# Two own-key tiles in one step, and repeated products for maxima, in a self-attention kernel

## The chip, the cores and the metric

The kernel runs on one core of a Trainium2 chip. The metric is device time in microseconds (us), the median of several runs. TensorE multiplies matrices into PSUM, VectorE (DVE) and ScalarE (ACT) work on its results, GpSimd (POOL) does some elementwise work, and SyncE (SP) issues the transfers.

## The reference

One decoder layer on x of 2048 rows by 256: self-attention with 16 heads of 16 numbers, cross-attention, and a ternary feed-forward part. Each has a layer norm ahead of it and adds to x. The change lies in self-attention alone:

```python
q = rope((xn @ wq).reshape(B, T, H, D))          # T 2048, H 16, D 16
lat = xn @ w_down
k, v = rope((lat @ wk_up)...), (lat @ wv_up)...
scores = einsum('bqhd,bkhd->bhqk', q, k) / sqrt(D)
allowed = (key // 64) <= (query // 64)           # pages of 64
attn = softmax(where(allowed, scores, min), axis=-1)
out = einsum('bhqk,bkhd->bqhd', attn, v) @ wo
```

The softmax is over up to 2048 keys for each of 2048 queries and 16 heads.

## The kernel before

`self_attention` first makes queries, keys and values (to about 76 us of the profiled execution), then runs attention (to about 515 us). `fold` and the rest follow and are not touched.

Queries stand in four blocks b of 512, heads in four groups g of G = 4, so there are 16 groups (b, g), numbered k = 0 to 15 in that order. Keys stand in tiles of 128. A group goes through the key tiles that its queries may see in **steps** s = 0 to 4b + 3. The last four steps are the block's own keys: own tile n is seen only by the queries from column 128n on, so these steps are 512, 384, 256 and 128 queries wide (`first_col`). Each step has three parts:

- scores (line 751): for each of four heads one TensorE product into that head's own bank `s_bank[h]`, with keys down the partitions and queries along the columns. Keys and queries are bf16 pieces in `k_stack` and `q_stack`, 98 or 102 rows of them.
- exps (line 640): ScalarE turns each head's bank into `probs`, which has two halves, taken in turn.
- weighing (line 763): `v_all` times `probs`, in four-byte numbers (two instructions for a product), the four heads side by side in four column groups of TensorE, added up over the steps in one bank, `o_bank`. A column of ones in `v_all` yields the sum of the exps.

Scores of a step stand one step ahead of the weighing: TensorE issues scores s + 1, then weighing s. At a group's end ScalarE copies `o_bank` (line 653), TensorE turns the copy in an "out" entry (line 739), and VectorE divides by the sums (lines 561 and 564).

The softmax needs each query's maximum before its first score, because the negated maximum is a **shift** that rides along as two rows of `q_stack`. So **units** of products (line 728) compute the scores a second time, with queries down the partitions, into one of three banks, and VectorE reduces each to maxima (line 538, `part_max`). A unit is one product of 512 keys or of 384, or several narrow ones with 512 columns in all. When all units of a group are reduced, VectorE negates the maxima (line 543), TensorE turns them in a "turn" entry (line 734), VectorE cuts them into two bf16 rows (lines 549 and 551), and SyncE sends them to `q_stack` (line 375). The group's first score waits for that transfer (`shift_sent`).

Units, turns and outs form one list of 592 entries in a fixed order. The planner `pace` decides ahead of time where in the stream of scores and weighings each entry is issued. It counts time in columns: a product costs its columns, a weighing four times its columns plus 400, a reduction 160 plus 2.47 for a column. It issues an entry as soon as, by its count, one of the three banks is free; where a group's shift has not landed (7600 columns after its turn has been read), it goes on issuing entries until it has. `due` holds how many entries stand ahead of each score and weighing; `maxima(upto)` on TensorE issues up to that number, and each entry waits until VectorE has read the bank three entries earlier (`m_read`). An entry of a group can be issued at most two groups ahead.

Of the kernel before, what the change touches and what calls it, by code (L numbers as in the profile page):

```python
# [21 lines left out]
ACT = mybir.ActivationFunctionType  # L22
# [3 lines left out]
P = 128  # L26
# [5 lines left out]
BLK = 512  # L32
NB = T // BLK
TPB = BLK // P
PAGE = 64
G = 4
NG = H // G
VW = D + 1
# [9 lines left out]
SHIFTED = TERM_ROWS + SHIFT_ROWS  # L48
STACK = SHIFTED + TPB
# [64 lines left out]
SCORES_EXTRA, WEIGH_EXTRA = 12, 400  # L114
# [5 lines left out]
def max_units(b):  # L120
# [6 lines left out]
        units += [[(h + n, r, b, keys, n * keys) for n in range(per)] for h in range(0, G, per)]  # L127
    return units

def first_col(b, s):  # L130
    return max(0, s - TPB * b) * P


def pace(units, steps, order):
# [8 lines left out]
            mine.insert(TURN_LAG, ("turn", k - 1, 0))  # L143
        waiting += mine
    waiting.append(("turn", len(order) - 1, 0))
    entries, due, read, outs = [], {}, [], []
    landed, negated = {}, {}
    now = 0

# [12 lines left out]
    def place():  # L162
# [13 lines left out]
        elif what == "unit" and n == len(units[order[k][0]]) - 1:  # L176
            negated[k] = read[-1] + NEG_MAX

    def step_of(work, k, columns):
        nonlocal now  # L180
        while may_place(k) and earliest() <= now:
            place()
        due[work] = len(entries)
        now += columns

    for k, (b, g) in enumerate(order):
        for s in range(steps[b]):
            if s == 0:
                while k not in landed:
                    place()  # L190
                while may_place(k) and max(now, earliest()) <= landed[k]:
                    place()
                now = max(now, landed[k])
            for h in range(G):
                step_of(("scores", b, g, s, h), k, BLK - first_col(b, s) + SCORES_EXTRA)
            if s or k:
                bb, gg, ss = (b, g, s - 1) if s else (*order[k - 1], steps[order[k - 1][0]] - 1)
                step_of(("weigh", bb, gg, ss), k, 4 * (BLK - first_col(bb, ss)) + WEIGH_EXTRA)
            if s == 0 and k:
                outs.append((k - 1, now + COPY_TRIP))  # L200
    step_of(("weigh", *order[-1], steps[order[-1][0]] - 1), len(order) - 1, 4 * P + WEIGH_EXTRA)
    outs.append((len(order) - 1, now))
    while waiting or outs:
        place()
    return entries, due

def self_attention(nc, ctx, io, keep, psum):
    def sb(name, shape, dt=F32):
# [5 lines left out]
    x, ident, v_all, attn = keep["x"], keep["ident"], keep["v_all"], keep["attn"]  # L214
    q_stack, k_stack = keep["q_stack"], keep["k_stack"]
    probs = sb("probs", [P, 2, G, BLK])
# [37 lines left out]
    s_bank = [banks(psum, h) for h in range(G)]  # L254
# [41 lines left out]
    out_done = sem("out_done")  # L296

    units = [max_units(b) for b in range(NB)]
    steps = [TPB * (b + 1) for b in range(NB)]

    order = [(b, g) for b in range(NB) for g in range(NG)]
    entries, due = pace(units, steps, order)
    at_of = {entry: at for at, entry in enumerate(entries)}

    def s_base(b, g):
# [15 lines left out]
    with nc.Block() as block:  # L323
# [250 lines left out]
        def _(act):  # L574
# [57 lines left out]
            def step(b, g, s):  # L632
                n = s_base(b, g) + s
                col = first_col(b, s)
                if n >= 2:

                    act.wait_ge(pv_done, n - 1)
                for h in range(G):
                    act.wait_ge(s_ready, n * G + h + 1)
                    nc.scalar.activation(probs[:, s % 2, h, col:BLK], s_bank[h][:, col:BLK], ACT.Exp,  # L640
                                         scale=ATTN_SCALE).then_inc(exp_done, 1)

            def group(b, g):
# [16 lines left out]
        def _(pe):  # L660
# [54 lines left out]
            def maxima(upto):  # L715
                nonlocal issued
                for at in range(issued, upto):
# [4 lines left out]

                        pe.wait_ge(m_read, at - MAX_BANKS + 1)
                    if what == "unit":
                        for h, r, c, keys, col in units[b][n]:
                            out = bank[:, col:col + keys]
                            rows = STACK if c == b else TERM_ROWS
                            last = nc.tensor.matmul(out, q_stack[b][0:rows, g * G + h, r * P:(r + 1) * P],  # L728
                                                    k_stack[c][0:rows, g * G + h, 0:keys], start=True, stop=True)
# [13 lines left out]

            def scores(b, g, s, h):
                n = s_base(b, g) + s
                col = first_col(b, s)
                if n:

                    pe.wait_ge(exp_done, (n - 1) * G + h + 1)
                rows = STACK if s >= TPB * b else SHIFTED  # L750
                nc.tensor.matmul(s_bank[h][:, col:BLK],  # L751
                                 k_stack[s // TPB][0:rows, g * G + h, (s % TPB) * P:(s % TPB + 1) * P],
                                 q_stack[b][0:rows, g * G + h, col:BLK], start=True, stop=True).then_inc(s_ready, 1)

            def weigh(b, g, s):
                n = s_base(b, g) + s
                col = first_col(b, s)
                pe.wait_ge(exp_done, n * G + G)
                if s == 0:

                    pe.wait_ge(o_copied, index(b, g))
                for h in range(G):
                    last = nc.tensor.matmul(o_bank[32 * h:32 * h + VW, col:BLK], v_all[:, s, g * G + h, :],  # L763
                                            probs[:, s % 2, h, col:BLK], start=s == 0, stop=s == steps[b] - 1)
                last.then_inc(pv_done, 1)

            def group(b, g):
# [1081 lines left out]
```

## Time and profile before

| what | us |
|---|---|
| median of 3 runs | 781.27 |
| lowest and highest | 779.21 and 783.09 |
| the profiled execution, as timed | 782.55 |
| its span, first to last instruction | 780.8 |
| TensorE (PE) busy in the span | 736.1 |
| VectorE (DVE) busy | 617.0 |
| ScalarE (ACT) busy | 424.1 |

The rows further down come from one profiled execution. TensorE's products are pipelined: a row's duration is that from the start of a group to the modelled end of its last product, some 0.2 us behind its last column. What a product costs in a stream is read from one row's start to the next one's. The granted clock is a share of full speed, 2.4 GHz; half of it is 1.2 GHz.

### The profile page before, as it was taken

Reading aid. Unit: us, or ns where it says so; the run is one execution under the profiler, and the core shown is the slowest. Engines: PE = TensorE matmul, PEld = TensorE weight load, DVE = VectorE, ACT = ScalarE, POOL = GpSimd, SP = SyncE. Lnnn points to the kernel's source line nnn. Section 1 sums busy time; section 2 is a strip of 40 time slices with the busy share of each in tenths; the row PEclk is TensorE's granted clock in tenths of the full one; section 3 lists DMA queues with packets and bytes.
Section 4 is the critical chain, followed back from the end, with each engine's and each line's share of the span. In section 5 each row is a group of like instructions: output and inputs, shape, how many; then the busy total and the mean of one; then the engine's idle time right before and its main releaser. Section 6 shows DMA issues by size and latency. Waiting matters only on the chain. (4 is left out here: it accounts for less than half of the span.)

```text
span 780.8 us, 12128 instructions
## 1 busy us (share of the span) xinstructions
PE 736.1 (94%) x4305; PEld 387.3 (50%) x4305; DVE 617.0 (79%) x1106; ACT 424.1 (54%) x883; POOL 152.8 (20%) x171
## 2 busy tenths in 40 slices
PE   7874898999999999999999999989899999999996
PEld 5442242333332333323232322248659999999986
DVE  4899799899989999999999970037746788888886
ACT  1454263677656667667676689952233333333354
POOL 2566000000000000000000000003224555565521
PEclk9997597899999999999999999999999999999999
DMA  7699341021000000000090000030002122222103
GB/s 215 176 250 277 62 123 28 15 69 28 28 1 2 1 2 2 1 1 1 6 309 2 1 2 1 1 118 2 0 1 69 64 78 84 84 84 84 42 1 108
DMA packets 27152, 47.32 MB, mean 61 GB/s; under 512 B 6112, under 2 KB 23008, under 8 KB 26336
## 3 DMA queue, kind: packets, MB, share of 16 engines
q1 hardware_dynamic: 25184, 43.94, 18.8%
q10 hardware_dynamic: 1920, 2.75, 1.2%
q8 instruction: 29, 0.48, 0.3%
q14 instruction: 19, 0.16, 0.1%
HBM read 38.16 MB, written 8.39 MB: 60 GB/s over the span
## 5 line engine op out<-in xcount | busy, mean ns | idle before, releaser
L640 ACT ACTIVATE probs<-psum 128x512 f32<-128x512 f32 (+3 forms) x640 | 289.1, 545 | 144.1 <-PE psum L751 143.5
L538 DVE TENSOR_REDUCE part_max<-psum 128x1 f32<-128x512 f32 (+3 forms) x560 | 338.4, 668 | 23.5 <-PE psum L728 16.8
L728 PE MATMUL psum<-k_stack,q_stack 96*128 96x512 bf16 (+4 forms) x640 | 197.1, 366 | 14.9 <-DVE psum L522 11.5
L751 PE MATMUL psum<-q_stack,k_stack 98*128 98x512 bf16 (+4 forms) x640 | 180.5, 355 | 1.6 <-DMA q_stack<-shift 1.4
L763 PE MATMUL psum<-probs,v_all 128*17 128x512 f32 (+3 forms) x1280 | 148.4, 536 | 0.0
L728 PEld LDWEIGHTS psum<-k_stack,q_stack 96*128 96x128 bf16 (+1 forms) x640 | 53.0, 99 | 181.0 <-DVE part_max L538 136.8
L751 PEld LDWEIGHTS psum<-q_stack,k_stack 98*128 98x128 bf16 (+1 forms) x640 | 60.4, 99 | 68.4 <-ACT probs L640 27.6
L931 POOL MEMSET eps<- 128x4 f32 x1 | 0.1, 103 | 441.3 <-POOLq L323 441.3
L1608 PE MATMUL psum<-ctx_part,qc_part 128*128 128x402 f32 x384 | 77.2, 350 | 1.8 <-PEq L916 1.8
L1698 PE MATMUL psum<-v_parts,p_part 128*128 128x512 f32 (+3 forms) x416 | 77.3, 342 | 0.0
L1608 PEld LDWEIGHTS psum<-ctx_part,qc_part 128*128 128x128 f32 x384 | 69.6, 189 | 3.3 <-issue 2.6
L1698 PEld LDWEIGHTS psum<-v_parts,p_part 128*128 128x128 f32 (+1 forms) x416 | 63.7, 188 | 9.5
L1551 ACT ACTIVATE e<-e,neg 128x1601 f32<-128x1601 f32 x16 | 26.2, 1635 | 66.9 <-DVE neg L1401 62.4
L1360 POOL TENSOR_TENSOR e<-zeros_s,row_fill 128x1608 f32<-128x1608 f32 x16 | 45.8, 2868 | 30.9 <-PE psum L1668 30.8
L1475 DVE TENSOR_TENSOR p_part<-psum,p_part 128x512 fp32r<-128x512 f32 x64 | 34.7, 585 | 20.9 <-ACT p_part L1561 20.6
L1561 ACT ACTIVATE p_part<-psum 128x512 fp32r<-128x512 f32 x64 | 29.6, 518 | 32.6 <-PE psum L1668 32.6
L561 DVE RECIPROCAL rsum<-psum 128x16 f32<-128x16 f32 x16 | 4.1, 258 | 51.8 <-PE psum L739 51.5
L763 PEld LDWEIGHTS psum<-probs,v_all 128*17 128x17 f32 x1280 | 21.3, 95 | 46.6 <-ACT probs L640 31.5
L1397 DVE COPY_PREDICATED e<-mask,psum 128x1608 f32<-128x1608 int32 x16 | 32.0, 1997 | 9.4 <-PE psum L1608 8.7
L1399 DVE TENSOR_REDUCE neg<-e 128x1 f32<-128x1601 f32 x16 | 29.1, 1822 | 0.6
L1668 PE MATMUL psum<-ident,e 128*128 128x128 f32 (+1 forms) x208 | 28.2, 274 | 1.0 <-DVE p_part L1475 0.7
L429 POOL TENSOR_TENSOR q_stack<-q_stack 128x512 f32<-128x512 f32 x16 | 22.7, 1442 | 15.2 <-DVE q_stack L479 15.2
(165 smaller groups left out, 670.3 us busy)
## 6 DMA issues: line engine op xcount, KB each, us to landing
mask<-in_mask SPq DMA_DIRECT2D x16, 800.5 KB, 4.3
pieces<-k_stack SPq DMA_DIRECT2D x24, 256.0 KB, 5.0
q_stack<-pieces SPq DMA_DIRECT2D x24, 256.0 KB, 4.3
k_stack<-pieces SPq DMA_DIRECT2D x24, 256.0 KB, 4.7
x_sb<-in_x SPq DMA_DIRECT2D x4, 512.0 KB, 8.9
out<-x_sb SPq DMA_DIRECT2D x8, 256.0 KB, 2.8
q_stack<-in_ctxT SPq DMA_DIRECT2D x1, 1601.0 KB, 11.0
probs<-in_cos ACTq DMA_DIRECT2D x4, 256.0 KB
```

What stands on the lines that cost most here:

```text
L538: nc.vector.tensor_reduce(part_max[:, h:h + m, r, c:c + 1], src, axis=AX_X, op=ALU.max).then_inc(m_read, 1)
L640: nc.scalar.activation(probs[:, s % 2, h, col:BLK], s_bank[h][:, col:BLK], ACT.Exp, scale=ATTN_SCALE).then_inc(exp_done, 1)
L728: last = nc.tensor.matmul(out, q_stack[b][0:rows, g * G + h, r * P:(r + 1) * P], k_stack[c][0:rows, g * G + h, 0:keys], start=True, stop=True)
L751: nc.tensor.matmul(s_bank[h][:, col:BLK], k_stack[s // TPB][0:rows, g * G + h, (s % TPB) * P:(s % TPB + 1) * P], q_stack[b][0:rows, g * G ...
L763: last = nc.tensor.matmul(o_bank[32 * h:32 * h + VW, col:BLK], v_all[:, s, g * G + h, :], probs[:, s % 2, h, col:BLK], start=s == 0, stop= ...
L1360: nc.gpsimd.tensor_tensor(e[:, h, :], zeros[:, :], value.to_broadcast([P, S2_EVEN]), ALU.add).then_inc(filled, 1)
L1397: nc.vector.copy_predicated(*quarters, e_bank[:, :, 0:QUARTER]).then_inc(e_taken, 1)
L1399: nc.vector.tensor_reduce(neg[:, h:h + 1], e[:, h, 0:S2], axis=AX_X, op=ALU.max).then_inc(max_done, 1)
L1475: nc.vector.tensor_tensor(p_parts[1][0:rows, j:j + m, :].rearrange("p j q -> p (j q)"), t_bank[n % 3][0:rows, 0:m * P], p_parts[0][0:rows, ...
L1561: nc.scalar.activation(p_parts[0][0:rows, j:j + m, :].rearrange("p j q -> p (j q)"), t_bank[n % 3][0:rows, 0:m * P], ACT.Copy).then_inc(p_ ...
L1608: last = nc.tensor.matmul(e_bank[:, n, 0:QUARTER], qc_parts[left][:, h, k, :], ctx_parts[right][:, k, c0:c1], start=(k, left, right) == pr ...
L1698: mm = nc.tensor.matmul(cols, p_parts[part][0:keys, j, :], values, start=j == 0 and part == 0, stop=end and part == 0)
```

## The change

The own tiles with 384 and with 128 queries share a step. `tiles_of` gives for a step a list of (tile, first query column, place in the bank): own tile 3's 128 queries go to columns 0 to 127 of the head's bank, own tile 1's 384 queries to columns 128 to 511. A group has 4b + 3 steps instead of 4b + 4, and its own steps are 512, 512 (two products for each head) and 256 wide. Scores of the shared step are eight products, one release for each head; its exps are four of 512 columns instead of four of 384 and four of 128; its weighing is two sets of four heads, the 128-wide one first. The number of steps is odd now, so the half of `probs` goes by the running number n of the step and not by s. Over the kernel 160 steps become 144, and 640 exps 576.

The planner's loops ahead of a group's first score call `place_late`: where the next bank comes free at least 512 columns later by the planner's count, the unit that was just issued is marked, and TensorE issues its products twice, into the same bank, with the release behind the second copy. 26 units are marked: one of 512 columns ahead of group 2's first score, two ahead of group 3's, sixteen ahead of group 4's (three of 384 columns and thirteen of 512) and seven ahead of group 8's.

```diff
+def tiles_of(b, s):
+    own = s - TPB * b
+    if own == 1:
+        return [(s + 2, 3 * P, 0), (s, P, P)]
+    return [(s, max(0, own) * P, max(0, own) * P)]
...
+    def place_late(k):
+        nonlocal now
+        gap = earliest() - now
+        if k and entries[-1][0] == "unit" and gap >= BLK:
+            again[len(entries) - 1] = 1
+            now += BLK
+        place()
...
             if s == 0:
                 while k not in landed:
-                    place()
+                    place_late(k)
                 while may_place(k) and max(now, earliest()) <= landed[k]:
-                    place()
+                    place_late(k)
...
-    steps = [TPB * (b + 1) for b in range(NB)]
+    steps = [TPB * b + 3 for b in range(NB)]
...
-                    nc.scalar.activation(probs[:, s % 2, h, col:BLK], s_bank[h][:, col:BLK], ACT.Exp,
+                    nc.scalar.activation(probs[:, n % 2, h, col:BLK], s_bank[h][:, col:BLK], ACT.Exp,
...
-                        for h, r, c, keys, col in units[b][n]:
+                        for h, r, c, keys, col in units[b][n] * (1 + again.get(at, 0)):
...
-                rows = STACK if s >= TPB * b else SHIFTED
-                nc.tensor.matmul(s_bank[h][:, col:BLK],
-                                 k_stack[s // TPB][0:rows, g * G + h, (s % TPB) * P:(s % TPB + 1) * P],
-                                 q_stack[b][0:rows, g * G + h, col:BLK], start=True, stop=True).then_inc(s_ready, 1)
+                for t, col, place in tiles_of(b, s):
+                    rows = STACK if t >= TPB * b else SHIFTED
+                    last = nc.tensor.matmul(s_bank[h][:, place:place + BLK - col],
+                                            k_stack[t // TPB][0:rows, g * G + h, (t % TPB) * P:(t % TPB + 1) * P],
+                                            q_stack[b][0:rows, g * G + h, col:BLK], start=True, stop=True)
+                last.then_inc(s_ready, 1)
...
-                for h in range(G):
-                    last = nc.tensor.matmul(o_bank[32 * h:32 * h + VW, col:BLK], v_all[:, s, g * G + h, :],
-                                            probs[:, s % 2, h, col:BLK], start=s == 0, stop=s == steps[b] - 1)
+                for t, col, place in tiles_of(b, s):
+                    for h in range(G):
+                        last = nc.tensor.matmul(o_bank[32 * h:32 * h + VW, col:BLK], v_all[:, t, g * G + h, :],
+                                                probs[:, n % 2, h, place:place + BLK - col],
+                                                start=s == 0, stop=s == steps[b] - 1)
```

The order moves at three places on TensorE. In the rows, before the change L728 is a unit, L751 scores, L763 a weighing, L734 a turn and L739 an out; behind the change the same five are L746, L769, L782, L752 and L757.

TensorE ahead of the first scores of group 4, which is (1,0), before:

```order
L763 MATMUL psum<-probs,v_all 17x256 x4
L728 MATMUL psum<-k_stack,q_stack 128x384 x3
L728 MATMUL psum<-k_stack,q_stack 128x512 x6
L734 MATMUL psum<-ident,neg_max 16x128
L728 MATMUL psum<-k_stack,q_stack 128x512 x8
L751 MATMUL psum<-q_stack,k_stack 128x512 x2
```

and behind the change:

```order
L782 MATMUL psum<-probs,v_all 17x128 x4
L782 MATMUL psum<-probs,v_all 17x384 x4
L746 MATMUL psum<-k_stack,q_stack 128x256 x2
L746 MATMUL psum<-k_stack,q_stack 128x384 x7
L746 MATMUL psum<-k_stack,q_stack 128x512 x12
L752 MATMUL psum<-ident,neg_max 16x128
L746 MATMUL psum<-k_stack,q_stack 128x512 x15
L769 MATMUL psum<-q_stack,k_stack 128x512 x2
```

Three 384-wide units and thirteen 512-wide ones are issued twice there; the 256-wide weighing now comes behind the first scores of group 4, where the 128-wide one was.

TensorE around the turn of group 8, which is (2,0), before:

```order
L751 MATMUL psum<-q_stack,k_stack 128x256 x3
L763 MATMUL psum<-probs,v_all 17x384 x4
L734 MATMUL psum<-ident,neg_max 16x128
L728 MATMUL psum<-k_stack,q_stack 128x512
L751 MATMUL psum<-q_stack,k_stack 128x128 x2
L728 MATMUL psum<-k_stack,q_stack 128x512
L751 MATMUL psum<-q_stack,k_stack 128x128 x2
L763 MATMUL psum<-probs,v_all 17x256 x4
L728 MATMUL psum<-k_stack,q_stack 128x512 x6
L751 MATMUL psum<-q_stack,k_stack 128x512 x2
```

and behind the change:

```order
L769 MATMUL psum<-q_stack,k_stack 128x256 x4
L746 MATMUL psum<-k_stack,q_stack 128x512
L782 MATMUL psum<-probs,v_all 17x128 x4
L782 MATMUL psum<-probs,v_all 17x384 x4
L746 MATMUL psum<-k_stack,q_stack 128x512
L752 MATMUL psum<-ident,neg_max 16x128
L746 MATMUL psum<-k_stack,q_stack 128x512 x15
L769 MATMUL psum<-q_stack,k_stack 128x512 x2
```

The last scores and all but one of the weighings of group 7 now stand ahead of the turn, and between the turn and the first scores there are units alone, seven of eight of them twice.

TensorE at the end of the last group, before:

```order
L751 MATMUL psum<-q_stack,k_stack 128x384 x4
L763 MATMUL psum<-probs,v_all 17x512 x4
L751 MATMUL psum<-q_stack,k_stack 128x256 x4
L763 MATMUL psum<-probs,v_all 17x384 x4
L751 MATMUL psum<-q_stack,k_stack 128x128 x4
L763 MATMUL psum<-probs,v_all 17x256 x4
L763 MATMUL psum<-probs,v_all 17x128 x4
L739 MATMUL psum<-ident,out_t 128x128 x4
```

and behind the change:

```order
L769 MATMUL psum<-q_stack,k_stack 128x128
L769 MATMUL psum<-q_stack,k_stack 128x384
L782 MATMUL psum<-probs,v_all 17x512 x4
L769 MATMUL psum<-q_stack,k_stack 128x256 x4
L782 MATMUL psum<-probs,v_all 17x128 x4
L782 MATMUL psum<-probs,v_all 17x384 x4
L782 MATMUL psum<-probs,v_all 17x256 x4
L757 MATMUL psum<-ident,out_t 128x128 x4
```

The 128-wide scores moved into the 384-wide step (the pair of rows at the top stands there four times, once for each head), and their weighing stands right ahead of the 384-wide one.

## Rows read from the trace of the kernel before

**Rows 1.** The page's slices: granted clock of TensorE, 40 slices of 19.5 us.

```profile
PEclk9997597899999999999999999999999999999999
```

**Rows 2.** Busy us (instructions) of PE, PEld, DVE, ACT, POOL; then clock, DMA share, GB/s.

```profile
330.00:464.00 134.00, 133.19 (x810) 40.52 (x808) 127.11 (x218) 91.41 (x194) 0.00 (x0) 1.00 0.15 47
```

**Rows 3.** Order of time, wait of group 4: start, us, engine, line, operation.

```profile
121.41 7.51 DVE L538 TENSOR_REDUCE part_max<-psum 128x1 f32<-128x512 f32 x13 [0.59 <-PE psum L728]
...
124.44 2.54 PE L728 MATMUL psum<-k_stack,q_stack 102*128 102x384 bf16 x6
...
129.29 0.37 PE L734 MATMUL psum<-ident,neg_max 128*16 128x128 f32 x1 [0.30 <-DVE neg_max L543]
...
134.72 1.06 PE L751 MATMUL psum<-q_stack,k_stack 98*128 98x512 bf16 x2
...
135.57 0.63 PE L728 MATMUL psum<-k_stack,q_stack 96*128 96x512 bf16 x1
```

**Rows 4.** The same view around the two waits, and behind attention.

```profile
128.00:130.00 2.00, 1.16 (x4) 0.20 (x3) 1.86 (x5) 0.00 (x0) 0.00 (x0) 0.54 0.00 0
140.00:142.00 2.00, 2.00 (x11) 1.03 (x13) 1.28 (x3) 1.18 (x3) 0.00 (x0) 0.54 0.00 0
222.00:224.00 2.00, 1.58 (x6) 0.64 (x7) 2.00 (x4) 0.14 (x1) 0.00 (x0) 0.94 0.00 0
226.00:228.00 2.00, 2.00 (x15) 0.85 (x8) 1.44 (x3) 1.26 (x4) 0.00 (x0) 0.71 0.00 0
582.00:586.00 4.00, 2.24 (x10) 1.52 (x9) 0.00 (x0) 1.26 (x2) 1.60 (x5) 1.00 0.01 2
```

**Rows 5.** Order of time, ScalarE behind the first wait.

```profile
135.45 2.31 ACT L640 ACTIVATE probs<-psum 128x512 f32<-128x512 f32 x4 [10.95 <-PE psum L751]
...
141.61 0.60 ACT L640 ACTIVATE probs<-psum 128x512 f32<-128x512 f32 x1 [0.68 <-PE psum L751]
```

**Rows 6.** Order of time, TensorE from the turn of group 8 on.

```profile
218.60 0.28 PE L734 MATMUL psum<-ident,neg_max 128*16 128x128 f32 x1
...
219.87 0.63 PE L763 MATMUL psum<-probs,v_all 128*17 128x256 f32 x8
...
223.39 0.70 PE L751 MATMUL psum<-q_stack,k_stack 98*128 98x512 bf16 x2
```

**Rows 7.** Order of time, TensorE in block 0.

```profile
97.82 0.39 PE L751 MATMUL psum<-q_stack,k_stack 102*128 102x128 bf16 x4
...
98.14 0.63 PE L763 MATMUL psum<-probs,v_all 128*17 128x256 f32 x8
...
98.69 0.60 PE L728 MATMUL psum<-k_stack,q_stack 102*128 102x512 bf16 x2
...
100.00 0.39 PE L728 MATMUL psum<-k_stack,q_stack 102*128 102x128 bf16 x4
...
100.22 0.38 PE L751 MATMUL psum<-q_stack,k_stack 102*128 102x512 bf16 x1
```

**Rows 8.** The page's costliest groups: busy us, mean ns, idle before.

```profile
L751 PEld LDWEIGHTS psum<-q_stack,k_stack 98*128 98x128 bf16 (+1 forms) x640 | 60.4, 99 | 68.4 <-ACT probs L640 27.6
```

**Rows 9.** Order of time, the tail: ScalarE's long stretch, then TensorE.

```profile
462.82 17.41 ACT L640 ACTIVATE probs<-psum 128x512 f32<-128x512 f32 x36 [1.05 <-PE psum L751]
...
478.10 0.99 PE L751 MATMUL psum<-q_stack,k_stack 102*128 102x384 bf16 x4
...
480.00 0.61 PE L751 MATMUL psum<-q_stack,k_stack 102*128 102x256 bf16 x4
...
480.54 0.84 PE L763 MATMUL psum<-probs,v_all 128*17 128x384 f32 x8
...
482.37 1.04 PE L751 MATMUL psum<-q_stack,k_stack 98*128 98x512 bf16 x4
...
483.34 0.41 PE L763 MATMUL psum<-probs,v_all 128*17 128x128 f32 x8
...
483.68 1.68 PE L751 MATMUL psum<-q_stack,k_stack 98*128 98x512 bf16 x4
```

More of the change, by code:

```diff
@@ L128, in max_units @@
     return units
+def tiles_of(b, s):
[3 more added lines that the diff above has]
+    return [(s, max(0, own) * P, max(0, own) * P)]
 def first_col(b, s):
-    return max(0, s - TPB * b) * P
+    return tiles_of(b, s)[0][2]
 def pace(units, steps, order):
@@ L145, in pace @@
     waiting.append(("turn", len(order) - 1, 0))
-    entries, due, read, outs = [], {}, [], []
+    entries, due, read, outs, again = [], {}, [], [], {}
     landed, negated = {}, {}
@@ L200, in pace @@
                 outs.append((k - 1, now + COPY_TRIP))
-    step_of(("weigh", *order[-1], steps[order[-1][0]] - 1), len(order) - 1, 4 * P + WEIGH_EXTRA)
+    step_of(("weigh", *order[-1], steps[order[-1][0]] - 1), len(order) - 1, 8 * P + WEIGH_EXTRA)
     outs.append((len(order) - 1, now))
@@ L204, in pace @@
         place()
-    return entries, due
+    return entries, due, again
 def self_attention(nc, ctx, io, keep, psum):
@@ L298, in self_attention @@
     units = [max_units(b) for b in range(NB)]
-    steps = [TPB * (b + 1) for b in range(NB)]
+    steps = [TPB * b + 3 for b in range(NB)]
     order = [(b, g) for b in range(NB) for g in range(NG)]
-    entries, due = pace(units, steps, order)
+    entries, due, again = pace(units, steps, order)
     at_of = {entry: at for at, entry in enumerate(entries)}
@@ L745, in scores @@
                 n = s_base(b, g) + s
-                col = first_col(b, s)
                 if n:
                     pe.wait_ge(exp_done, (n - 1) * G + h + 1)
-                rows = STACK if s >= TPB * b else SHIFTED
-                nc.tensor.matmul(s_bank[h][:, col:BLK],
-                                 k_stack[s // TPB][0:rows, g * G + h, (s % TPB) * P:(s % TPB + 1) * P],
-                                 q_stack[b][0:rows, g * G + h, col:BLK], start=True, stop=True).then_inc(s_ready, 1)
+                for t, col, place in tiles_of(b, s):
[4 more added lines that the diff above has]
+                last.then_inc(s_ready, 1)
             def weigh(b, g, s):
                 n = s_base(b, g) + s
-                col = first_col(b, s)
                 pe.wait_ge(exp_done, n * G + G)
```

## The prediction

> **What bounds the kernel now.** I read the page's slices first, then busy times by stretch, then the order of time around the places that the change touches.
>
> Self-attention's attention part runs from about 76 to 515 us of a span of 780.8 us. The slices show TensorE's granted clock below full in the slices from 78 to 98 us (mean 0.5) and from 117 to 156 us (0.7, then 0.8) [rows 1]; before 76 us and behind 515 us the change touches nothing. From 330 to 464 us TensorE counts as busy for 133.2 of 134 us and VectorE for 127.1 [rows 2]: two engines side by side, TensorE without a gap, VectorE with about 5% left. So TensorE's time there is on the path, and VectorE lets it gain some 5% before it becomes the bound. From about 464 us the units for maxima are used up; ScalarE then runs 36 exps in one unbroken stretch of 17.41 us [rows 9], 0.484 us each or 1.93 us for a step of four heads.
>
> Ahead of the first score of group (1,0), the fifth, TensorE waits for the shift. Thirteen reductions on VectorE take 7.51 us, so a unit is read every 0.58 us, while TensorE has only 0.2 us of streaming for it: six products of 384 columns spread over 2.54 us [rows 3]. In that thin stretch the clock fell: 128 to 130 us has a mean of 0.54, so it fell about 0.16 us in, at 128.2; it came back at about 141.8 (0.54 over 140 to 142) [rows 4]. The first two scores of the group start at 134.72 and the unit behind them at 135.57 [rows 3]: 0.425 us a product, which is 512 columns at 1.2 GHz. Ahead of group (2,0) the same happens on a smaller scale: mean 0.94 over 222 to 224, 0.71 over 226 to 228 [rows 4], so half clock from 223.8 to 227.2.
>
> **Part 1, the shared step, where TensorE bounds.** Each of the 16 groups has one step fewer; the products and their columns stay. What goes is what a step costs besides columns.
> The switch from scores to weighing: four 128-wide scores start at 97.82 and the weighing at 98.14 [rows 7]. Four 128-wide products of a unit take 0.22 us from start to start (100.00 to 100.22) [rows 7], so 0.10 us of the 0.32 is the switch. One switch per group goes.
> The fixed part of a weighing: the 256-wide one takes 0.55 us (98.14 to 98.69) [rows 7] for 4 x 256 columns, 0.427 us at 2.4 GHz, so 0.12 us is fixed; the 128-wide one takes 0.34 (483.34 to 483.68) [rows 9], 0.213 of it columns, so 0.13 is fixed. In the shared step two sets of heads stand back to back. No row shows two full sets without a wait between them, so the bound is from 0 (each pays its own) to 0.14 us saved (the second loads under the first).
> A group thus gains 0.10 to 0.24 us; I take 0.17. Groups 4 to 13 (ten) run where TensorE has no gap [rows 2]: **1.7 us** (1.0 to 2.4). In groups 0 to 3 VectorE sets when the shift of group 4 is ready (13 reductions without a gap up to 128.9 [rows 3]), so I take **0** (0 to 0.9).
> A shared step also has eight scores with eight weight loads. A load's mean is 99 ns [rows 8], longer than the 55 ns of a 128-wide product, yet four such products followed each other in 0.22 us [rows 7], so loads overlap and I add nothing. The Trainium skill, "TensorE: Matmul & The Clock Gate", section "LDWEIGHTS (loading the stationary operand)", has a load take its columns over 1.2 GHz, 107 ns for these; if that paced short products, four would take 0.43 us, and the row says 0.22. By the rule the saving would be some 0.2 us a group smaller, and the time 3 us later.
>
> **Part 2, the shared step in the tail.** Two groups end after the units are used up. From the 384-wide scores at 478.10 to the end of the 128-wide weighing at 483.68 is 5.58 us now [rows 9]. With the change the same stretch holds a 512-wide step at ScalarE's pace (1.93 to 1.96 us), the 256-wide scores (480.00 to 480.54, 0.54), the weighing of 128 + 384 (1.00 to 1.13), the next group's scores (482.37 to 483.34, 0.97) and the 256-wide weighing (0.55): 5.0 to 5.15. That is 0.43 to 0.58 a group, **1.0 us** for two (0.8 to 1.3, since the last group also has a wait for its 128-wide exps that goes).
>
> **Part 3, the repeated units.** The planner marks 26 units: one ahead of group 2, two ahead of group 3, 16 ahead of group (1,0) and seven ahead of group (2,0). In the two long waits VectorE reads a 512-wide unit every 0.6 us and a 384-wide one every 0.46, and a second copy adds 0.22 or 0.16 us at full clock, so both copies end before the next bank is free, and the reduction starts no later. Cost: 0, and VectorE's pace is the cover; if the clock were down, two copies would take 0.85 us and the cover would be gone (last rival). The three early ones stand where TensorE has little idle time: 3 x 0.2, bounds 0 to 0.65, I take **-0.3 us**.
> What they are worth is the clock behind the wait. TensorE's share of streaming rises from some 35% (0.216 of 0.6) to some 70%. Does that hold the clock? The nearest row is 582 to 586 us: 2.24 of 4.00 us busy, 56%, clock 1.00 throughout [rows 4]. It is a stretch of four-byte products, so I count it as likely, not certain.
> First wait: from 134.72 to 141.84 TensorE worked at half clock without a gap; half of 7.1 us is 3.55. ScalarE's first eight exps run from 135.45 to 142.21 [rows 5] where eight at 0.484 and one copy of 0.63 need 4.5, so by that engine 2.3 go. If weighing also starts earlier than its half-clock place, it is up to 4.0. I take 3.2, less 0.2 because behind the wait a 256-wide weighing (0.55) is left where it was a 128-wide one (0.34): **3.0 us** (2.1 to 3.8).
> Second wait: half of 3.3 us is 1.65, and I take 1.5. But work leaves the wait: now the 128-wide scores and the 256-wide weighing (219.87) lie between the turn at 218.60 and the first score at 223.39 [rows 6]; in the new order (the second place shown with the change) the group's last scores stand ahead of the turn and the 256-wide weighing behind the first scores of group (2,0). That is 0.22 + 0.55 us that TensorE no longer does while it waits, 0.6 where VectorE covers a part of it: **0.9 us** (0.2 to 1.65).
> ScalarE has 64 exps fewer; outside the tail it waits for scores anyway. SyncE's, GpSimd's and VectorE's instructions are the same in number.
>
> **The sum:** 1.7 + 0 + 1.0 + 3.0 + 0.9 - 0.3 = 6.3 us. The profiled execution took 782.55 us, 1.28 above the median of the runs, 781.27; off the median it is **775.0 us**. With the clock held, the bounds add up to between 3.5 and 10 us of gain: 771.2 to 777.8.
>
> **Rivals.**
> *The clock falls in spite of the repeats,* late in each wait. For it: from 78 to 98 us the mean clock was 0.5 [rows 1], although units ran there at half clock and so filled more of VectorE's pace; that did not raise it. Against it: holding is not raising, and 582 to 586 held [rows 4]. Then 1.7 + 1.0 - 0.8 (work moved out of waits) - 0.3 = 1.6 us remain: 779.7. Chance 0.12.
> *Steps save nothing where TensorE seems to bound,* because the planner places units by VectorE's pace and VectorE takes over: part of its 5% [rows 2] would then be hand-over between reductions, not room. Then part 1 falls and the clock's gain shrinks to VectorE's idle time in the two cold stretches, some 3 us: 3 + 1.0 - 0.3 = 3.7: 777.6. Chance 0.10.
> *Weight loads pace the 128-wide scores* of the shared step, which alternate with 384-wide ones as no row shows: 4 x (99 - 55) ns = 0.18 us in each of 16 groups, 2.8 us [rows 7, 8]: 777.8. Chance 0.04. This is what the Trainium skill's section on LDWEIGHTS, cited above, would do here.
> *Slower:* the clock is already down when the repeats begin or falls early among them. At half clock two copies take 0.85 us against VectorE's 0.6, so each repeated unit lengthens the wait by 0.25 us and delays the turn behind it. 20 units of 512 x 0.25 and three of 384 x 0.18 are 5.5 us; with 0.8 moved and 0.3 early against 2.7 saved, 3.9 slower: 785.2. It decides from about seven units at half clock on. Against it: TensorE enters both waits from streaming at full clock [rows 3]. Chance 0.08.
>
> **How the numbers follow.** The forecast has 0.66. Less than half a per cent (3.9 us) is about what a measurement of this kernel can't tell from no change. Faster by more means under 777.4: most of the forecast's span and a little of the second rival, 0.64; within: the rest of the forecast, the first three rivals, 0.29; slower 0.07. The range leaves out the slower rival and the outermost gains, and allows for the runs' own scatter: 770.0 to 780.5.
>
> **What would show it.** Clock 1.00 from 126 to 142 and from 220 to 228 us; the first eight exps of group (1,0) done within 4 to 5 us, not 6.8 (135.45 to 142.21). 576 exps and 0.49 us each in the tail. A weighing of 128 + 384 of 1.00 to 1.13 us. End of attention near 509 us instead of 515. I am wrong if the clock row shows 0.5 in the waits, if reductions stand further apart than 0.6 us there, or if VectorE's share in the long stretch rises to 98% and the end doesn't move.

## The result, and the profile after

The changed kernel takes 772.99 us (median of 4 runs, 771.89 to 774.58) against 780.84 of the kernel before on the same chip: a ratio of 0.9899 [0.9872, 0.9925], 7.85 us less, where 6.3 were forecast. The profiled execution has a span of 772.0 us (before 780.8).

The page's slices of the changed kernel, granted clock of TensorE, as [rows 1]:

```profile
PEclk9988599999999999999999999999999999999999
```

The low slices of the first wait are gone; the one cold stretch left in attention is that at its start. Busy times by stretch, with the columns of [rows 2], in and behind the two waits and over groups 9 to 11 (from one group's copy of `o_bank` to that three groups on):

```profile
128.00:130.00 2.00, 1.30 (x5) 0.20 (x3) 1.86 (x5) 0.00 (x0) 0.00 (x0) 1.00 0.00 0
140.00:142.00 2.00, 2.00 (x21) 1.11 (x21) 1.60 (x3) 1.10 (x3) 0.00 (x0) 1.00 0.00 0
222.00:224.00 2.00, 1.82 (x14) 0.96 (x11) 2.00 (x5) 2.00 (x5) 0.00 (x0) 1.00 0.00 0
255.17:352.57 97.40, 97.40 (x610) 31.46 (x609) 93.46 (x164) 66.78 (x136) 0.00 (x0) 1.00 0.01 1
```

The clock is 1.00 where [rows 4] had 0.54, 0.54 and 0.94, and TensorE is still busy without a gap in the long stretch. The order of time of the changed kernel (start, us, engine, line, operation; L746 is a unit, L769 scores, L782 a weighing, L752 a turn, L757 an out):

```profile
122.61 1.06 PE L782 MATMUL psum<-probs,v_all 128*17 128x128 f32 x16
123.60 0.88 PE L746 MATMUL psum<-k_stack,q_stack 102*128 102x256 bf16 x5
...
131.23 7.27 DVE L556 TENSOR_REDUCE part_max<-psum 128x1 f32<-128x512 f32 x12
...
134.59 0.60 PE L769 MATMUL psum<-q_stack,k_stack 98*128 98x512 bf16 x2
...
135.07 2.06 ACT L658 ACTIVATE probs<-psum 128x512 f32<-128x512 f32 x4 [11.63 <-PE psum L769]
...
137.47 2.27 ACT L658 ACTIVATE probs<-psum 128x512 f32<-128x512 f32 x4
...
214.41 0.20 DVE L561 TENSOR_REDUCE neg_max<-part_max 128x16 f32<-128x48 f32 x1
...
214.78 0.27 PE L752 MATMUL psum<-ident,neg_max 128*16 128x128 f32 x1
...
220.02 0.60 PE L769 MATMUL psum<-q_stack,k_stack 98*128 98x512 bf16 x2
...
280.67 0.60 PE L769 MATMUL psum<-q_stack,k_stack 102*128 102x128 bf16 x4
...
281.11 0.38 PE L746 MATMUL psum<-k_stack,q_stack 96*128 96x512 bf16 x1
...
287.73 0.63 ACT L671 ACTIVATE out_t<-psum 128x512 f32<-128x512 f32 x1
...
288.20 0.59 PE L769 MATMUL psum<-q_stack,k_stack 98*128 98x512 bf16 x2
...
288.64 0.60 PE L757 MATMUL psum<-ident,out_t 128*128 128x128 f32 x4
...
455.12 18.95 ACT L658 ACTIVATE probs<-psum 128x512 f32<-128x512 f32 x40 [1.15 <-PE psum L769]
...
470.40 1.05 PE L769 MATMUL psum<-q_stack,k_stack 102*128 102x128 bf16 x8
...
472.37 0.93 PE L769 MATMUL psum<-q_stack,k_stack 102*128 102x256 bf16 x4
...
473.23 1.06 PE L782 MATMUL psum<-probs,v_all 128*17 128x128 f32 x16
...
475.75 1.47 PE L769 MATMUL psum<-q_stack,k_stack 98*128 98x512 bf16 x4
```

Around group 4's first score twelve reductions of 512 columns take 7.27 us, 0.6 each, as those of 512 columns did before, so the second copies delay none. The first score starts at 134.59 (134.72 in [rows 3]), and the eighth exp behind it ends at 137.47 + 2.27 = 139.74, not at 142.21 as in [rows 5].

To see where the time went, attention is cut in five, in the one trace of each kernel, by starts that all the kernels have: the first unit, group 4's first score, and ScalarE's copies of `o_bank` at the ends of groups 6, 8, 13 and 15.

| kernel | to group 4's first score | to copy 6 | to copy 8 | to copy 13 | to copy 15 | sum | ratio of times [95%] |
|---|---|---|---|---|---|---|---|
| before | 58.44 | 67.32 | 57.97 | 190.21 | 63.29 | 437.23 | |
| after | 58.65 | 62.69 | 57.88 | 187.20 | 62.55 | 428.98 | 0.9899 [0.9872, 0.9925] |
| repeat_only | 59.09 | 64.31 | 56.77 | 190.21 | 63.29 | 433.66 | 0.9947 [0.9925, 0.9968] |
| share_only | 59.14 | 64.10 | 60.32 | 187.17 | 62.54 | 433.28 | 0.9942 [0.9916, 0.9968] |
| first_wait_only | 58.60 | 62.69 | 59.09 | 187.19 | 62.54 | 430.12 | 0.9894 [0.9869, 0.9919] |
| half_copy | 58.93 | 64.07 | 57.88 | 187.17 | 62.54 | 430.59 | 0.9948 [0.9926, 0.9970] |
| three_copies | 59.11 | 62.69 | 58.09 | 187.15 | 62.54 | 429.58 | 0.9879 [0.9849, 0.9910] |
| late_out | 58.57 | 62.55 | 57.49 | 187.64 | 64.03 | 430.28 | 0.9893 [0.9868, 0.9919] |
| late_only | 58.60 | 65.79 | 59.05 | 187.63 | 64.02 | 435.09 | 0.9964 [0.9947, 0.9980] |
| share_late | 58.56 | 61.77 | 59.34 | 186.73 | 63.89 | 430.29 | 0.9888 [0.9869, 0.9907] |
| group0_too | 57.13 | 62.69 | 57.88 | 187.20 | 62.54 | 427.45 | 0.9865 [0.9841, 0.9889] |
| warm_start | 57.12 | 62.69 | 57.88 | 187.16 | 62.54 | 427.39 | 0.9877 [0.9852, 0.9903] |
| all_three | 57.36 | 61.75 | 59.33 | 186.70 | 63.89 | 429.03 | 0.9884 [0.9862, 0.9906] |
| weigh_by_head | 59.46 | 62.74 | 57.90 | 187.25 | 62.56 | 429.91 | one run, 776.80 us |

The last three stretches of kernels that run the same order there agree within about 0.1 us, while the first scatters (58.60 to 59.46 over after, first_wait_only and weigh_by_head, whose order is the same there) and a whole time is uncertain by some 2 us. So what follows is read from the stretches. The labels are those of the experiments below; each ratio is to the kernel before on the same chip.

### The profile page after: what moved, and what is told of

Its sections match the earlier page's. It is cut to its first block and busy times, and to the rows that moved or that the text cites. A ratio compares the mean times of both kernels' runs of the same rounds, so it can differ in the third digit from the quotient of the medians.

```text
span 772.0 us, 12100 instructions
## 1 busy us (share of the span) xinstructions
PE 729.8 (95%) x4331; PEld 389.4 (50%) x4331; DVE 616.0 (80%) x1106; ACT 417.6 (54%) x819; POOL 152.5 (20%) x171
## 5 line engine op out<-in xcount | busy, mean ns | idle before, releaser
L658 ACT ACTIVATE probs<-psum 128x512 f32<-128x512 f32 (+1 forms) x576 | 282.9, 583 | 142.8 <-PE psum L769 142.6
L746 PE MATMUL psum<-k_stack,q_stack 96*128 96x512 bf16 (+4 forms) x666 | 199.2, 360 | 14.3 <-DVE psum L540 11.5
L769 PE MATMUL psum<-q_stack,k_stack 98*128 98x512 bf16 (+4 forms) x640 | 174.4, 350 | 1.9 <-DMA q_stack<-shift 1.5
L746 PEld LDWEIGHTS psum<-k_stack,q_stack 96*128 96x128 bf16 (+1 forms) x666 | 53.0, 98 | 183.6 <-DVE part_max L556 141.8
L782 PE MATMUL psum<-probs,v_all 128*17 128x512 f32 (+3 forms) x1280 | 144.7, 533 | 0.0
L769 PEld LDWEIGHTS psum<-q_stack,k_stack 98*128 98x128 bf16 (+1 forms) x640 | 60.0, 98 | 67.1 <-ACT probs L658 26.0
L1628 PE MATMUL psum<-ctx_part,qc_part 128*128 128x402 f32 x384 | 77.2, 350 | 1.8 <-PEq L936 1.8
L782 PEld LDWEIGHTS psum<-probs,v_all 128*17 128x17 f32 x1280 | 22.6, 95 | 41.5 <-ACT probs L658 27.8
```

The costliest lines, as they stand in the source:

```text
L658: nc.scalar.activation(probs[:, n % 2, h, col:BLK], s_bank[h][:, col:BLK], ACT.Exp, scale=ATTN_SCALE).then_inc(exp_done, 1)
L769: last = nc.tensor.matmul(s_bank[h][:, place:place + BLK - col], k_stack[t // TPB][0:rows, g * G + h, (t % TPB) * P:(t % TPB + 1) * P], q_ ...
L1628: last = nc.tensor.matmul(e_bank[:, n, 0:QUARTER], qc_parts[left][:, h, k, :], ctx_parts[right][:, k, c0:c1], start=(k, left, right) == pr ...
```

## The experiments

**One part alone.** share_only keeps the shared step and takes the second copies away; repeat_only is the kernel before, in its own order, with `place_late` and the second copies (15 units marked ahead of group 4, four ahead of group 8).

```diff
-                        for h, r, c, keys, col in units[b][n] * (1 + again.get(at, 0)):
+                        for h, r, c, keys, col in units[b][n]:
```

> The order of the changed kernel with the shared step, but no unit is repeated. By the terms of the prediction the shared step alone gives 1.7 (ten groups) + 1.0 (tail) less 0.8 for work moved out of the waits: 1.9 us less than before, a ratio of 0.9976. By the trace of the changed kernel (its progress against the one before outside the two waits, 0.4 + 2.6 + 1.7 us) it gives 4.7 us, 0.994. By the rival that steps save nothing where VectorE takes over, 1 us at most, 0.999. In all three the granted clock falls to half in both waits as before, near 128 to 142 and for some 3 us around group 8's first score.

> The steps and the order of before, with repeated units where its own planner marks them: fifteen ahead of group 4, four ahead of group 8. By the prediction's terms the clock holds in the first wait and gives 3.2 us; in the second only four units are filled, so 0 to 1.5 us: 3.2 to 4.7 us less than before, 0.994 to 0.996. If the clock's gain were taken by VectorE, under 1.5 us. If the shared step and the clock add up, this run and the one with the shared step alone sum to the changed kernel's 7.9 us.

From the kernel before to repeat_only the second stretch falls by 3.01 us, the third by 1.20, the last two by nothing: the repeats work only at the two waits. From repeat_only to the changed kernel, with the clock held in both, the shared step gives 1.62, -1.11, 3.01 and 0.74 us: 4.26 in all, where the forecast had 1.9 (1.7 + 1.0, less 0.2 and 0.6 for work that leaves the waits). share_only's ratio, 0.9942, is some 4.5 us less than before, near the 4.7 read from the changed kernel's trace and not near the 1.9. The two parts nearly add up: 3.57 and 3.95 us of attention against 8.25 for both.

In share_only the clock falls in both waits. Busy times by stretch, share_only:

```profile
126.00:128.00 2.00, 1.38 (x4) 0.29 (x3) 2.00 (x4) 0.00 (x0) 0.00 (x0) 0.87 0.00 0
...
136.00:138.00 2.00, 2.00 (x12) 0.38 (x11) 0.81 (x2) 1.22 (x3) 0.00 (x0) 0.57 0.41 98
...
218.00:220.00 2.00, 1.25 (x4) 0.38 (x4) 2.00 (x5) 0.00 (x0) 0.00 (x0) 0.91 0.03 4
...
226.00:228.00 2.00, 2.00 (x13) 0.94 (x15) 1.50 (x4) 1.69 (x4) 0.00 (x0) 0.88 0.00 0
```

From the means: half clock from 127.5 to 137.7 and from 219.6 to 226.5, 10.2 and 6.9 us, where [rows 4] had 13.6 and 3.4. How long a dip lasts is itself not steady, so the price of the first dip depends on the kernel in which it is taken: 3.01 us in the old order, 64.10 - 62.69 = 1.41 in the new.

**The first wait alone, and half a copy.**

```diff
-                        for h, r, c, keys, col in units[b][n] * (1 + again.get(at, 0)):
+                        for h, r, c, keys, col in units[b][n] * (1 + again.get(at, 0) * (at < 100)):
```

> The changed kernel without the seven repeats ahead of group 8. If the second dip is worth what the prediction took (1.5 us before the moved work), this run is 1.5 us slower than the changed kernel: 6.4 us less than before, 0.992, with a clock at half for about 3 us around group 8's first score and at full in the first wait. If the longer wait with units alone makes the dip longer than before (13 us as in the first wait), it loses 3 to 4 us and stands at 4 to 5 us less, 0.994.

```diff
-                        for h, r, c, keys, col in units[b][n] * (1 + again.get(at, 0)):
+                        half = [(h, r, c, keys // 2, col) for h, r, c, keys, col in units[b][n]] * again.get(at, 0)
+                        for h, r, c, keys, col in half + units[b][n]:
```

> The changed kernel with first copies of half the keys, so that TensorE streams for some 53% of VectorE's pace instead of 70%. If the clock holds as in the stretch of before from 582 to 586 us (56% busy, clock 1.00), the time is that of the changed kernel, 7.9 us less than before, 0.990, and the clock is 1.00 in both waits. If that stretch was no guide for products with thin duty, the clock falls in one or both waits and the time is that of the shared step alone, 2 to 5 us less than before, 0.994 to 0.998.

first_wait_only is the changed kernel up to copy 6 and loses 1.21 us in the next stretch: that is what the seven repeats ahead of group 8 are worth. half_copy puts half a copy ahead of each marked unit. Busy times by stretch, half_copy:

```profile
130.00:132.00 2.00, 1.50 (x6) 0.34 (x6) 1.82 (x5) 0.00 (x0) 0.00 (x0) 1.00 0.00 0
132.00:134.00 2.00, 1.84 (x6) 0.58 (x7) 2.00 (x5) 0.00 (x0) 0.00 (x0) 0.50 0.03 4
...
138.00:140.00 2.00, 2.00 (x15) 0.66 (x8) 1.38 (x3) 1.21 (x3) 0.00 (x0) 0.79 0.01 0
...
218.00:220.00 2.00, 1.56 (x7) 0.41 (x8) 1.82 (x5) 0.00 (x0) 0.00 (x0) 1.00 0.01 2
```

The clock fell at 132.0, 3.8 us later than in the kernel before, was back at 138.8, and the stretch is 1.38 us longer than in the changed kernel. In the second wait it held, and the stretch reads 57.88 as in the changed kernel. Full copies held it in both.

**A third copy.**

```diff
-                        for h, r, c, keys, col in units[b][n] * (1 + again.get(at, 0)):
+                        for h, r, c, keys, col in units[b][n] * (1 + 2 * again.get(at, 0)):
```

> The changed kernel with three copies of each marked unit. Three take 0.65 us at full clock where VectorE reads a unit in 0.6, so if VectorE's pace is the cover that makes the second copy free, a third is not: the waits of groups 4 and 8 grow by about 0.05 us and the launch of each product for 23 units, 1 to 2 us in all, the clock staying at 1.00: 6 to 7 us less than before, 0.991. If the wait is set by something else (the transfer of the shift), the time is that of the changed kernel, 0.990.

The third copy costs 0.21 us at the second wait; at the first, 59.11 lies in that stretch's scatter. The whole times are not told apart; the stretches add up to 0.6 us more, where 1 to 2 were expected.

**Where the step's larger gain comes from.** Part 1 of the forecast gave a group 0.17 us; groups 9 to 13 show 3.01 us, 0.60 each. TensorE streams the same columns there in repeat_only and in the changed kernel (164.3 us, with a weighing counted at four times its columns: one score more and one unit fewer), so the whole gain is time besides columns. The order of time of repeat_only where group 9 ends (L649 is the next group's exps, L772 group 9's last weighing, L662 the copy of `o_bank`, L760 scores, L748 the out):

```profile
287.06 2.06 ACT L649 ACTIVATE probs<-psum 128x512 f32<-128x512 f32 x4 [0.55 <-PE psum L760]
...
287.98 0.41 PE L772 MATMUL psum<-probs,v_all 128*17 128x128 f32 x8
...
288.99 0.63 ACT L662 ACTIVATE out_t<-psum 128x512 f32<-128x512 f32 x1
...
288.99 0.60 PE L760 MATMUL psum<-q_stack,k_stack 98*128 98x512 bf16 x2
...
289.76 0.63 PE L748 MATMUL psum<-ident,out_t 128*128 128x128 f32 x4 [0.17 <-DVE part_max L547]
```

Two scores started at 288.99 stream for 2 x 0.213 us, so TensorE is free at 289.42 and starts the out at 289.76: 0.34 us of waiting. What it waits for is the copy, which ends at 289.62; VectorE, which the row names, had read the bank that the out goes to by 289.05. The outs of groups 8 to 12 wait 0.33, 0.33, 0.34, 0.61 and 0.34 us in this kernel, 1.95 in all, and as long in the kernel before. The changed kernel's rows above have scores at 288.20, free at 288.63, and the out at 288.64. The planner's allowance for the copy, 1800 columns from the group's last weighing to its out, was too small for a last step 128 wide: the next group's first exps stand ahead of the copy on ScalarE (287.06 to 288.99), and the weighing behind which the out follows is short. late_out raises it on repeat_only, late_only on the kernel before, share_late on the changed kernel. With it the planner also marks 24 units and not 19 in late_out, 28 and not 26 in share_late:

```diff
-SHIFT_TRIP, COPY_TRIP = 7600, 1800
+SHIFT_TRIP, COPY_TRIP = 7600, 2600
```

> The steps of before with the repeats (as in the run with repeats alone, 3.9 us less than before), and one number of the planner changed: it counts 2600 columns instead of 1800 from a group's last weighing to its out entry, so TensorE reaches the out about 0.33 us later. Theory from the traces: of the half microsecond that a group is shorter in the changed kernel, about 0.25 is TensorE's wait for ScalarE's copy of the sums ahead of the out, which the new order no longer has. Then groups 8 to 11 go from 33.0 us to about 32.8, and the time falls by 2 to 3 us against the run with repeats alone, to 0.991. Rival: all of the half microsecond is the step's fixed cost (switch, weight loads, ScalarE's issue); then the periods stay at 33.0 us and the time at 0.995.

> The kernel before with that one number changed, no shared step and no repeats. By the wait for the copy alone (14 groups at 0.25 to 0.3) it gives 3.5 to 4 us, 0.995, with the clock down in both waits as before. If the gain of the late out came only with a clock held through the waits, it gives under 1 us, 0.999.

> The changed kernel with 2600 instead of 1800 columns between a group's last weighing and its out. The run with repeats and the late out on the old steps (7.4 us less than before) already reaches the group periods of the changed kernel, 32.2 to 32.4 us. If the shared step's own fixed cost (0.24 us by the rows of a switch and a second set of weight loads) comes on top of that, periods fall to about 32.1 us and attention is another 2 us shorter: 9.5 us less than before, 0.988. If the shared step's gain was the out's wait and nothing else, this run equals the changed kernel: 0.990, periods 32.4 to 32.7.

Order of time of late_out, the same place:

```profile
287.25 0.63 ACT L662 ACTIVATE out_t<-psum 128x512 f32<-128x512 f32 x1
...
288.13 0.60 PE L748 MATMUL psum<-ident,out_t 128*128 128x128 f32 x4
```

The out no longer waits, and groups 9 to 13 take 187.64 us with the old steps, against 190.21 in repeat_only and 187.20 with the shared step. Of these 2.57 us some 1.9 are time besides columns: the five waits go from 1.95 to 0.2. The other 0.64 is put off: late_out issues three units fewer there (307 products of units against 310), and the last two groups take 0.74 us more. Over groups 9 to 15 the one number yields 1.83 us, and the shared step 3.75. late_only, without repeats, has 187.63 in groups 9 to 13, so this gain doesn't hang on the clock; over the whole of attention it has 2.14 us, less than the 3.5 to 4 that were expected. On the changed kernel the same number gives 0.92 ahead of copy 6 and 0.47 in groups 9 to 13, and costs 1.46 around the second wait and 1.34 in the tail. No out of groups 8 to 12 waited for its copy there any more, and the 0.47 is work put off as well (304 products of units against 309). The two edits are substitutes for this term and don't add up.

**The order of the shared weighing.** weigh_by_head lets each head's two products follow each other.

```diff
-                for t, col, place in tiles_of(b, s):
-                    for h in range(G):
+                for h in range(G):
+                    for t, col, place in tiles_of(b, s):
```

> The changed kernel with the shared step's weighing issued head by head (128 and then 384 columns of one head, then the next head) instead of set by set. Set by set it takes 0.99 us in the trace, the time of one 512-wide set, so the second set's loads hide under the first. If they hide because another head's products run meanwhile, head by head takes longer than 0.99 us (up to 4 x 0.99, if heads no longer run side by side). If the order is of no matter, it takes 0.99 us again.

The shared weighing takes 1.01 us in place of 0.99 in 15 of the groups, and no stretch behind the first moved by more than 0.05 us: in either order the second set pays next to no fixed part of its own.

**Repeats in the cold stretch.** The slower rival lives where the clock is already down, as it is at the start of attention. group0_too allows repeats ahead of group 0, and so marks 19 more units; warm_start adds 40 filler products ahead of attention; all_three is group0_too with the allowance of 2600.

```diff
-        if k and entries[-1][0] == "unit" and gap >= BLK:
+        if entries and entries[-1][0] == "unit" and gap >= BLK:
```

> The changed kernel with the repeats ahead of group 0's first score as well: nineteen units more, which TensorE begins at half clock. By the prediction's slower rival two copies then take 0.85 us against VectorE's 0.6, and the first score of group 0 moves from 90.2 by up to 19 x 0.25, some 4 us later: 4 us less than before instead of 8, 0.995. If steady work brings the clock up within a few us, as it did behind the first waits, the delay is 1 to 2 us and some 1.5 us come back behind the wait: 0.990.

Ahead of attention, in warm_start alone:

```diff
+            for n in range(40):
+                nc.tensor.matmul(x_bank[n % 2], warm[:, 0:P], warm[:, P:P + BLK], start=True, stop=True)
```

> As the run before, and 40 products of no use (512 columns each, into a bank that is free there) in the gap of 65 to 76 us in which TensorE waits for the stacks. If these keep the clock at full, both copies of group 0's units fit into VectorE's pace, the clock is 1.00 from 65 us to the end of attention, and the stretch of 90 to 94 us, at half clock now, gives 1.5 to 2 us: 9.5 us less than before, 0.988. If VectorE sets when group 4's shift is ready in any case, the gain ends there and the time is the changed kernel's, 0.990. If the products run past the stacks' arrival, it is later.

> The changed kernel with the late out and with repeats ahead of group 0 as well, meant as the fastest. Repeats at group 0 gave 1.5 us of attention against the changed kernel (first unit to last copy 427.5 against 429.0), the late out 0 to 2 us: 9.5 to 11.5 us less than before, 0.985 to 0.988.

Busy times by stretch, group0_too:

```profile
76.00:78.00 2.00, 0.79 (x6) 0.70 (x7) 1.19 (x3) 0.00 (x0) 0.02 (x1) 0.50 0.60 201
80.00:82.00 2.00, 2.00 (x8) 0.85 (x7) 1.75 (x4) 0.00 (x0) 0.00 (x0) 0.53 0.40 72
82.00:84.00 2.00, 2.00 (x14) 0.75 (x12) 1.94 (x4) 0.00 (x0) 0.00 (x0) 1.00 0.43 44
```

At half clock two copies fill TensorE, and the clock was back at 81.9, where the kernel before stayed at half to about 94. Group 0's first score came 13.97 us after the first unit, against 14.30 in the changed kernel, and group 4's after 57.13 us, against 58.44 at best in the kernels without these repeats. The rival's mechanism, repeats that lengthen a cold wait, doesn't show even where the clock is down. At the two later waits a clock that is down among full copies didn't occur, so it wasn't seen there. In warm_start the fillers kept the clock up to the first units:

```profile
66.00:68.00 2.00, 2.00 (x10) 1.68 (x9) 2.00 (x4) 0.79 (x2) 0.23 (x1) 1.00 0.84 248
76.00:78.00 2.00, 1.40 (x11) 0.91 (x12) 1.45 (x3) 0.00 (x0) 0.00 (x0) 0.81 0.77 262
80.00:82.00 2.00, 2.00 (x9) 0.81 (x8) 1.92 (x4) 0.00 (x0) 0.00 (x0) 0.84 0.42 46
```

It fell at 77.2 all the same and came back at 80.7; the stretch is 57.12, so nothing beyond group0_too was gained. all_three is no better either. group0_too has the lowest ratio of all, 0.9865 [0.9841, 0.9889], at 771.83 us; that it beats the changed kernel is read from the first stretch alone, since the intervals overlap.

## Why the prediction was right in sum and wrong in two terms

The gain of 7.85 us is above the forecast of 6.3, because one term was far too small, and another had the wrong size the other way. That the sum came so near is in part luck: a wait that part 1 left out gave 1.95 us in groups 9 to 13 alone, and groups 7 and 8 lost 1.11 where the forecast had a loss of 0.26.

| term | forecast | measured, between which kernels |
|---|---|---|
| repeats, first wait | 3.2 | 3.01, before to repeat_only |
| repeats, second wait | 1.5 | 1.20, the same |
| early repeats (the first of the three stands ahead of group 1's first score, not group 2's) | -0.3 | not told apart: first stretch 58.44 to 58.65 |
| shared step, groups 4 to 6 | 0.5, less 0.2 | 1.62, repeat_only to after |
| shared step, groups 7 and 8 | 0.34, less 0.6 | -1.11 |
| shared step, groups 9 to 13 | 0.85 | 3.01 |
| tail, groups 14 and 15 | 1.0 | 0.74 |

**What bounds: right, but for "without a gap".** TensorE's time was on the path in groups 9 to 13. Over groups 9 to 11 it fell by 1.8%, 99.22 to 97.40 us, and VectorE let it: 93.46 of 97.40 us busy in the changed kernel, with 164 instructions, as many as repeat_only has in the same groups:

```profile
255.92:355.14 99.22, 98.71 (x612) 31.08 (x610) 93.87 (x164) 67.97 (x148) 0.00 (x0) 1.00 0.01 1
```

The rival in which VectorE takes over falls for this stretch.

**Part 1: mis-sized, 0.17 us a group against 0.60.** The forecast took the middle between two bounds for the weighing and left a term out. Row by row it is now: the switch, 0.10 as forecast; the fixed part of the second weighing, near the upper bound, for the shared weighing takes 122.61 to 123.60, 0.99 us, of which 4 x 512 columns are 0.85, so one fixed part of 0.14 is paid and not two, which saves 0.13; and 0.39 (1.95 for five) for TensorE's wait ahead of the out. These make 0.62 against 0.60. The wait is the error, a term put at nothing: it stood in the trace before, behind each group's end, but the forecast read the rows of the steps that were merged and not the place where the group ends. Its reading that TensorE has no gap hid the wait: a row's modelled end lies some 0.2 us behind its last column, so that of 0.34 us of waiting 0.17 shows as idle.

**Weight loads: the rival fell.** Four scores, two of 128 and two of 384 columns, go from 280.67 to 281.11: 0.44 us for 1024 columns, 0.427 of streaming. The Trainium skill, "TensorE: Matmul & The Clock Gate", section "LDWEIGHTS (loading the stationary operand)", has a load of 128 columns take 107 ns. Were each 128-wide product held up for as long, the four would take 0.53 us, an estimate from that figure and 0.16 us for each 384-wide one; this trace does not show it.

**The tail: 0.74 against 1.0.** The shared step takes 470.40 to 472.37, 1.97 us, just above the forecast's 1.93 to 1.96. (The mean of 0.484 us an exp mixed widths: the last four of the 36 exps in [rows 9] are 384 wide, as the last four of the 40 above are 256 wide. The 512-wide ones alone take 0.49 us in both.) But the last of the 256-wide scores waits until the shared step's last exp frees its bank, so the four take 472.37 to 473.23: 0.86 us where the forecast had 0.54, read at a place without that wait. So group 14's stretch, up to the end of its 256-wide weighing, takes 470.40 to 475.75, 5.35 us; it was 5.58, and 5.0 to 5.15 were forecast.

**Part 3: right in mechanism, nearly in size.** The clock held, so the rival in which it falls is out; 512-wide reductions kept their pace of 0.6 us (the 0.58 of [rows 3] averages nine of them with four of 384 columns, and the six products there are three of each width), and the eighth exp ended 139.74 - 135.07 = 4.67 us after the first began. The row that the forecast leant on, 582 to 586 us [rows 4], was a weak guide: half copies held the clock in one wait and not in the other.

**The work that leaves the second wait: mis-sized, 0.6.** The wait itself is as long as before: 5.61 us from VectorE's negation of group 8's maxima to the group's first score, 214.41 to 220.02 in the changed kernel and 217.78 to 223.39 before. In repeat_only it is 214.88 to 220.49. The negations in the kernel before and in repeat_only:

```profile
217.78 0.20 DVE L543 TENSOR_REDUCE neg_max<-part_max 128x16 f32<-128x48 f32 x1
...
214.88 0.20 DVE L552 TENSOR_REDUCE neg_max<-part_max 128x16 f32<-128x48 f32 x1
```

What differs is the work that TensorE does meanwhile. In both kernels with the old steps it starts the 384-wide weighing, the 128-wide scores and the 256-wide weighing there, 1.28 us of columns; in the changed kernel it starts units alone. That work now stands ahead of the negation, with 0.43 us of units more, and from copy 6 to the negation the changed kernel takes 17.13 us against 15.73 in repeat_only. Behind the first score 0.28 of these 1.40 us come back. The forecast counted the turn as the wait's start and so only 0.77 of the 1.28, and took 0.6. A part of the loss is a shift between rows of the table: three units (0.64 us) that repeat_only issues ahead of copy 6 come behind it in the changed kernel, and are in the 1.62 of groups 4 to 6. late_out, whose order also clears this wait of other work, pays 0.72 there against repeat_only, with old steps.

## What to carry to other kernels

Where TensorE waits for a slower engine's pace and its clock falls, its own products issued a second time into the same bank can keep the clock up, at no cost that these runs show as long as both copies end within that pace: here 4.2 us for nineteen units. When a step is removed, follow also what comes behind the group's end, and ask which wait the old last step had made; a planner's constant that is too small for one shape can hide a third of a microsecond per group. And cut two traces at starts that both have before believing a sum: here two wrong terms of opposite sign hid in a sum that came out nearly right.

## What the runs showed that was not expected

- The length of a cold stretch is not steady: 13.6 and 3.4 us in the kernel before, 10.2 and 6.9 in share_only, so a repeat's worth at one wait ran from 1.41 to 3.01 us.
- Half copies put the fall off by 3.8 us in the first wait; in the second none came.
- A clock held at 1.00 by fillers up to attention's start still fell 77.2 us into the span. Without fillers, second copies brought a clock that was already down back at 81.9, while in the kernel before it stayed at half to about 94.
- An allowance of the planner, raised by 800 columns, yields a ratio of 0.9964 [0.9947, 0.9980] on the kernel before and nothing beside the shared step.
